# An attention and mixture-of-experts layer: routing weights, row sums, zero fills, weight loads and first maxima moved

## The edit

The zero fills of xd and the loads of the first four experts' weights are issued by SyncE, between the stores of the first steps, and no longer by ScalarE. The request for unit 0's maxima goes out before the stores of the last three steps, and the wait for all those stores moves to where their rows are read; TensorE waits for the last result at unit 0's first weighted sum. The routing weights are computed behind the last expert step. All row sums are computed in the output part, whose products rotate over four banks of PSUM where they had two.

```diff
 sync:
+            sp.wait_ge(s_mem, 1)
+            for q in range(4):
+                k0, k1 = XTILES * q // 4, XTILES * (q + 1) // 4
+                sp.dma_start(xd[TOK + k0 * P:TOK + k1 * P, :]..., zero...).then_inc(s_zero, 16)
+            for e in range(RING):
+                load_expert(e)
+                store_y(e, e % 2)
-            with sp.Fori(0, (NT - 4) // 2) as i:
+            with sp.Fori(0, (NT - 4 - RING) // 2) as i:
                 for h in range(2):
-                    store_y(i * 2 + h, h)
+                    store_y(i * 2 + (RING + h), h)
...
             store_max(0)
-            for n in (NF - 4, NF - 3, NF - 2, NF - 1):
-                store_y(n, n % 2)
-            for h in range(2):
-                sp.wait_ge(f_ys[h], YS_ALL[h])
+            store_y(NF - 4, (NF - 4) % 2)
             load_max(0)
             store_max(1)
+            for n in (NF - 3, NF - 2, NF - 1):
+                store_y(n, n % 2)
...
                 if lu == UNITS // 2 + 2:
+                    for h in range(2):
+                        sp.wait_ge(f_ys[h], YS_ALL[h])
                     for t in range(4):
                         load_rows(t)
 scalar:
             for h in range(2):
                 act.wait_ge(a_qst[h], 16 + 48 * (NT // 2))
-            for q in range(4):
-                ...
-                act.dma_start(xd[TOK + k0 * P:TOK + k1 * P, :]..., zero...).then_inc(s_zero, 16)
             tanh(0, 0)
...
                 act_step(n, n % 2)
-                load_expert(n - 1)
 vector:
             ev_y(NF - 1, (NF - 1) % 2)
+            route_weights()
...
-                if lu == UNITS - 2:
-                    route_weights()
-                    dve.wait_ge(s_bias, 16)
-                    rows_sum(0)
-                    rows_sum(1)
+            dve.wait_ge(s_bias, 16)
             for t in range(NT):
...
-                if t >= 2:
-                    rows_sum(t)
+                rows_sum(t)
...
-                V.tensor_tensor(fb[:, t % 2, :], fx[:, t % 4, :], bank[t % 2][:, 0:D], ALU.add)...
+                V.tensor_tensor(fb[:, t % 2, :], fx[:, t % 4, :], bank[t % 4][:, 0:D], ALU.add)...
 tensor, weighted():
                     pe.wait_ge(t_v[lu // 4 % 2], lu // 8 * 16 + 16)
+                    if lu == 0:
+                        pe.wait_ge(f_ye, NF)
 tensor:
-            pe.wait_ge(f_ye, NF)
             pe.wait_ge(t_red, 32)
...
-                if t >= 2:
-                    pe.wait_ge(o_done, t - 1)
+                if t == 0:
+                    pe.wait_ge(t_red, 16 * UNITS)
+                if t >= 4:
+                    pe.wait_ge(o_done, t - 3)
                 for c in range(PAIRS):
-                    last = mm(bank[h][:, 0:D], ct[t][:, c, :], wo[:, c, :], ...)
+                    last = mm(bank[t % 4][:, 0:D], ct[t][:, c, :], wo[:, c, :], ...)
```

More of the change, by code:

```diff
@@ L308, in store_y, with load_expert @@
                 sp.dma_start(yd[ds(n * P, P), :], y_sb[:, h, :]).then_inc(f_ys[h], 16)
-            with sp.Fori(0, (NT - 4) // 2) as i:
+            def load_expert(e):
+                o = e * 2 * WS + WS
+                sp.dma_start(big[:, o:o + GU].rearrange("p (k n) -> p k n", k=KC),
+                              exp_gu[e].rearrange("(k p) n -> p k n", p=P)).then_inc(s_wexp[e], 16)
+                sp.dma_start(big[:, o + GU:o + WS].rearrange("p (k n) -> p k n", k=IC),
+                              exp_dn[e].rearrange("(k p) n -> p k n", p=P)).then_inc(s_wexp[e], 16)
+            sp.wait_ge(s_mem, 1)
+            for q in range(4):
+                k0, k1 = XTILES * q // 4, XTILES * (q + 1) // 4
+                sp.dma_start(xd[TOK + k0 * P:TOK + k1 * P, :].rearrange("(k p) d -> p k d", p=P),
+                              zero[:, :].unsqueeze(1).to_broadcast([P, k1 - k0, D])).then_inc(s_zero, 16)
+            for e in range(RING):
+                load_expert(e)
+                store_y(e, e % 2)
+            with sp.Fori(0, (NT - 4 - RING) // 2) as i:
                 for h in range(2):
-                    store_y(i * 2 + h, h)
+                    store_y(i * 2 + (RING + h), h)
             store_y(NT - 4, 0)
@@ L537, in _ @@
         def _(act):
[L539 to L544, removed]
             for h in range(2):
@@ L621, in _ @@
                 act.wait_ge(a_qst[h], 16 + 48 * (NT // 2))
-            for q in range(4):
-                k0, k1 = XTILES * q // 4, XTILES * (q + 1) // 4
-                act.dma_start(xd[TOK + k0 * P:TOK + k1 * P, :].rearrange("(k p) d -> p k d", p=P),
-                              zero[:, :].unsqueeze(1).to_broadcast([P, k1 - k0, D])).then_inc(s_zero, 16)
             tanh(0, 0)
@@ L1029, in _ @@
                 dve.wait_ge(o_st[t % 2], 16 * (t // 2 + 1))
-                V.tensor_tensor(fb[:, t % 2, :], fx[:, t % 4, :], bank[t % 2][:, 0:D], ALU.add).then_inc(o_done, 1)
+                V.tensor_tensor(fb[:, t % 2, :], fx[:, t % 4, :], bank[t % 4][:, 0:D], ALU.add).then_inc(o_done, 1)
         @block.tensor
@@ L1285, in _ @@
             for t in range(NT):
-                h = t % 2
                 if t == LATE:
@@ L1289, in _ @@
                 pe.wait_ge(o_ct[t], 16)
-                if t >= 2:
-                    pe.wait_ge(o_done, t - 1)
+                if t == 0:
+                    pe.wait_ge(t_red, 16 * UNITS)
+                if t >= 4:
+                    pe.wait_ge(o_done, t - 3)
                 for c in range(PAIRS):
-                    last = mm(bank[h][:, 0:D], ct[t][:, c, :], wo[:, c, :], start=c == 0, stop=c == PAIRS - 1)
+                    last = mm(bank[t % 4][:, 0:D], ct[t][:, c, :], wo[:, c, :], start=c == 0, stop=c == PAIRS - 1)
                 last.then_inc(o_mm, 1)
```

## The computation

```python
xn = layernorm(x)
# attention: 16 query heads of 16 columns, 4 key/value heads, values of 64 columns
qkv = xn @ W_attn;  q, k = rope(q), rope(k)
probs = softmax(q @ k.T / 4.0)
attn = (probs @ v).reshape(B, L, 1024) @ W_out + b_out
# experts: 8 of 256 -> 512 -> 256, the best 2 for each row, and a base expert for all rows
p = softmax(xn @ gate_w);  w, idx = top_k(p, 2);  w = w / w.sum()
y_e = (silu(g) * u) @ expert_down[e]          # g, u = halves of xn @ expert_gate_up[e]
out = x + attn + sum(w_e * y_e) + base_y
```

## The kernel as it stood

| what | before |
|---|---|
| median of three runs | 974.76 us (974.38 to 974.93) |
| profiled execution: its own time | 974.66 us |
| profiled execution: span | 972.8 us |
| TensorE busy | 895.7 us (92%) |
| GpSimd busy | 624.1 us (64%) |
| share of the chain that ended last: TensorE, VectorE, issue, DMA | 81%, 5%, 5%, 4% |
| DMA busy share, 12 us stretches from 48 to 108 us | 0.93, 0.96, 0.90, 0.87, 0.84 (264 to 292 GB/s) |
| TensorE busy, 411 to 874 us (attention) | 459.23 of 463 us |
| TensorE busy, 874 to 914 us | 27.32 of 40 us |
| TensorE busy, 914 to 972 us (output part) | 56.06 of 58 us |

### Its profile

How to read it: one execution, slowest core, us unless ns; L and a number is a source line. 1 busy time by engine, 2 the same in 40 slices (tenths; PEclk the granted TensorE clock), 3 DMA queues, 4 the chain that set the end, 5 groups by cost and what they waited for, 6 DMA issues and landing times.

```text
span 972.8 us, 15462 instructions
## 1 busy us (share of the span) xinstructions
PE 895.7 (92%) x4822; PEld 484.9 (50%) x4823; DVE 639.5 (66%) x994; ACT 440.8 (45%) x723; POOL 624.1 (64%) x344
## 2 busy tenths in 40 slices
PE   3676899999989999799999999999999999998698
PEld 2454788878778777433333333333333333322487
DVE  5855655454535667468777687777778777776465
ACT  1551223222222222266666666666666666665100
POOL 2550279833523000089999999999999999999300
PEclk9997999999989999899999999999999999999799
DMA  6798732133361112212121221112332432100462
GB/s 217 210 269 294 246 132 76 49 113 113 113 178 49 44 39 60 69 36 77 44 72 34 61 67 55 53 52 61 98 105 66 109 91 68 39 30 26 130 208 74
DMA packets 128908, 95.57 MB, mean 98 GB/s; under 512 B 33168, under 2 KB 119440, under 8 KB 128848
## 3 DMA queue, kind: packets, MB, share of 16 engines
q1 hardware_dynamic: 112752, 65.04, 23.2%
q10 hardware_dynamic: 11360, 15.08, 4.6%
q0 software_dynamic: 4736, 14.68, 4.6%
HBM read 55.05 MB, written 39.71 MB: 97 GB/s over the span
## 4 chain that ended last, share of the span: by engine, by line
PE 81%; DVE 5%; issue 5%; DMA 4%; SPq 1%; ACT 1%; POOL 1%; ACTq 1%; POOLq 0%; DVEq 0%
PE ps L1241 26%; PE ps_s L1229 11%; PE ps_f L1098 9%; PE ps L1119 9%; PE ps_f L1220 6%; PE ps_s L1293 6%; PE ps_s L1098 4%; PE ps L1195 3%; PE ps_f L1105 2%; PE ps L1187 2%; DMA xt_in<-xd 2%; DMA kd<-wrk 2%; PE ps L1210 1%; PE ps_s L1080 1%; DVE wts L832 1%
## 5 line engine op out<-in xcount | busy, mean ns | idle before, releaser
L922 DVE TENSOR_REDUCE mpart<-ps_f 128x2 f32<-128x1024 f32 x240 | 288.4, 1211 | 116.0 <-PE ps_f L1220 109.4
L694 ACT ACTIVATE big<-ps_s 128x1024 f32<-128x1024 f32 x256 | 261.7, 1022 | 127.8 <-PE ps_s L1229 111.3
L521 POOL TENSOR_TENSOR big<-big 128x1024 f32<-128x1024 f32 x128 | 298.9, 2368 | 6.5 <-ACT big L694 6.1
L1241 PE MATMUL ps<-big,mid 128*64 128x512 f32 x1024 | 278.4, 622 | 4.0 <-ACT r_eq L669 0.4
L526 POOL TENSOR_TENSOR big<-big 128x1024 f32<-128x1024 f32 x64 | 150.9, 2361 | 122.1 <-ACT big L694 121.9
L1229 PE MATMUL ps_s<-QT_r,KT_r 64*128 64x512 f32 x512 | 128.8, 500 | 16.4 <-ACT big L694 11.3
L1229 PEld LDWEIGHTS ps_s<-QT_r,KT_r 64*128 64x128 f32 x512 | 48.1, 184 | 184.3 <-ACT big L694 160.0
L1241 PEld LDWEIGHTS ps<-big,mid 128*64 128x64 f32 x1024 | 51.9, 135 | 98.3 <-issue 97.4
L1220 PE MATMUL ps_f<-KT_r,QT_r 64*128 64x512 f32 x480 | 95.6, 395 | 0.0
L1098 PE MATMUL ps_f<-big_r,xT_hi 128*128 x232 | 76.8, 412 | 0.0
L1119 PE MATMUL ps<-big_r,wrk_r 128*128 x312 | 62.1, 297 | 6.0 <-issue 2.6
(11 more groups left out here) (156 smaller groups left out, 1314.8 us busy)
## 6 DMA issues: line engine op xcount, KB each, us to landing
qd<-wrk SPq DMA_DIRECT2D x16, 512.0 KB, 3.3
mid<-qd SPq DMA_DIRECT2D x32, 256.0 KB, 3.0
cd<-big SPq DMA_DIRECT2D x32, 256.0 KB, 2.1
big<-cd SPq DMA_DIRECT2D x14, 512.0 KB, 5.2
yd<-wrk SPq DMA_DIRECT2D x55, 128.0 KB, 1.7
xt_in<-xd SPq DMA_DIRECT2D x39, 128.0 KB, 2.0
big<-L_ffn_expert_gate_up ACTq DMA_DIRECT2D x4, 1024.0 KB, 5.1
big<-L_ffn_expert_gate_up POOLq DMA_DIRECT2D x4, 1024.0 KB, 6.3
```

Source lines behind the costliest of these rows:

```text
L521: nc.gpsimd.tensor_tensor(o, o, probs[:, kt, :, :], ALU.add).then_inc(t_add, 1)
L694: nc.scalar.activation(probs[:, kt, :, :], ps_s[:, :].rearrange("p (h q) -> p h q", h=2), ACT.Exp, scale=SCALE).then_inc(t_e, 1)
L922: V.tensor_reduce(mpart[:, v % 2, 4 * qt:4 * qt + 4].rearrange("p (e k) -> p e k", k=2)[:, :, kc], ps_f[kc][:, :].rearrange("p (e k) -> p ...
L1241: last = mm(ps_ctx[e * DV:(e + 1) * DV, :], v_nat[:, lu // 4 % 2, kt, :], probs[:, kt, e, :], start=kt == 0, stop=kt == 7)
```

## Timing with the edit

Change in run time: -2.4%.

The changed kernel takes 950.90 us, the median of four runs (949.19 to 951.38), where the kernel before took 974.57 us on the same chip: a ratio of 0.9755, with a 95% interval of 0.9739 to 0.9771. That is 23.7 us less. The profiled execution took 950.59 us; its span is 948.8 us against 972.8 us.

The account below looks back on a forecast made before the run. The prediction took TensorE to bound the kernel almost everywhere: savings of 6.9, 5 and 11.5 us sum to 23.4 us, less 1.4 us for late stores, giving 22 us less, 952.8 us, with a range of 947 to 960 us.

Parts of the forecast that it names:

- three holes in TensorE's stream: TensorE's idle times of 7.82 us at the start, 3.98 us before the first scores and 10.65 us before the output part; 23.4 us saved.
- the hole at the end: Before the output part, TensorE idles 10.65 us behind VectorE operations ending with GpSimd's adds; 11.5 us saved, slow clock included.
- the maxima: Before the first scores, requesting them some 15 us earlier removes TensorE's 3.98 us idle time and some half-clock time; 5 us saved.
- the fills: Before the second tile, ScalarE's 7.44 us of issuing zero fills starts TensorE 7.82 us late; moving them to SyncE saves 6.9 us.
- the loss taken off for late stores: At the start, the first four tiles' stores queue behind zero fills and weights on one queue; 1.4 us lost.
- both waits: Late in attention, a routing weight takes 11.25 us and the next operation between SBUF operands 5.51 us, ending with GpSimd's adds.
- The row sums' new place: At the output part's start, row sums still wait for GpSimd, but four banks let TensorE run ahead; no separate size.

## Review

### Why the prediction was right

The prediction was 952.8 us, and 950.9 us were measured: 23.7 us gained where 22 us were forecast. It found the three holes in TensorE's stream, and each closed. Of its four terms, the hole at the end and the maxima came out larger than forecast (by 0.5 and 1.4 us), the fills as forecast, and the loss taken off for late stores had the right size for a wrong reason; that the sum lies so near is in part luck.

**The main cause** is the last hole in TensorE's stream, between the last attention units and the output part: 12.0 us, half of the gain. VectorE's operations between two SBUF operands, and the small tensor_scalar of the routing weights, waited for GpSimd's adds in the last units, and the softmax sums, ScalarE's exponentials and TensorE's scores waited behind them. With the two row sums alone put back into the last unit but one, the kernel took 962.56 us; with the same row sums there and GpSimd's adds cut to 8 of 512 columns, 950.14 us, and the addition fell from 11.48 us to 0.43 us. The prediction's reading that these operations end as GpSimd's adds do was thus right. Its size, 11.5 us, was 0.5 us too small.

**The two parts are not equal.** The prediction told of both waits and priced them together. Alone in the old place, the routing weights (11.26 us on VectorE) cost 1.7 us by the ratios, (0.9772 - 0.9755) x 974.57, and the row sums 10.6 us, (0.9864 - 0.9755) x 974.57. The first is inside the noise of the ratios, and TensorE's idle time of 1.67 us in that kernel's trace bears it out. The weights' wait ran beside one of 8.01 us that VectorE had anyway, for the softmax sums of the last unit but one; the row sums waited twice, for two runs of adds (11.48 and 5.30 us). So VectorE turns to the inverse of those softmax sums 8.7 us after it began to scale the context in the changed kernel, 12.6 us with the weights put back, and 20.7 us with the row sums put back.

**The row sums' new place.** The prediction said that they would still wait for GpSimd and that four banks would let TensorE run ahead. The first one takes 7.23 us, and TensorE works through two tiles meanwhile. The banks' own share is small: the first sum into `fb` ended at 898.01 us, and TensorE began the third tile at 897.41 us. With two banks that tile would have waited about 0.6 us, an estimate from these two rows that no run measured.

**The maxima.** The prediction gave 5 us, 3.98 us of idle time and a part of the slow clock. This term was too small: from the last expert product to the fourth scores the changed kernel needs 6.4 us less. With the request alone put back behind the last stores the kernel took 957.19 us, and that stretch grew by 6.4 us again. Of these, 4.1 us are TensorE's idle time. Behind it TensorE ran at half clock (a granted clock of 0.52 from 403.5 to 410 us, 1.2 GHz of 2.4 GHz: four products took 1.97 us, and 1.08 us later), and the other 2.3 us come with that.

**The fills, and the step that failed.** The prediction gave 6.9 us for the fills' issue on ScalarE, and they were there at the second tile, to a tenth. With the fills alone back on ScalarE the kernel took 959.36 us; slower, as that term says, but the issue took longer there than before (10.14 against 7.44 us), so this run does not measure the term. Then the prediction took off 1.4 us, because the first stores would queue behind the fills and the weights. The loss was of that size (6.9 us became 5.5 us at the end of the experts), but that was not its cause. VectorE's copy of a step's result waits for the store of two steps before, and the copies at 103.21, 109.62 and 114.96 us each followed TensorE's product at once.

What the rows show instead is the clock. The lead of VectorE's copies is 6.0 us in the second step (93.73 us, before 99.72 us) and 5.0 us in the third (103.21 us, before 108.25 us): two losses of 0.9 us each, from the 6.9 us of the second tile. The first: VectorE ranks the experts from 77.70 to 83.95 us, and TensorE, now at full clock (2.4 GHz), is through with its products beside that at 81.62 us and stands idle for 3.80 us. After 1.4 us more of products at full clock it runs at half clock (granted 0.50 from 87 to 90 us; two products of 512 columns in 1.06 us at 87.04 us, 0.63 us at 91.01 us). Before, it ran at half clock while that ranking ran (granted 0.50 from 84.8 to 90.2 us), where VectorE was the later of the two, and was back at full clock when the ranking ended. The second: behind an idle time of 2.76 us TensorE runs at half clock at once (0.51 from 100.3 to 103.8 us), and the copy waits for it; before, behind 2.78 us, its products began at full clock at 106.28 us and the clock fell 1.2 us later, with the last of them. At about 285 us 0.4 us came back; what gave them is not shown. All this is read from the traces; no run isolated it. The second loss, TensorE and VectorE, before and after:

```profile
106.28 0.48 PE L1119 MATMUL ps<-QT_r,wrk_r 128*128 128x256 f32 x2 [2.78 <-DVE w_in_r L783]
...
108.25 0.42 DVE L787 COPY wrk<-ps 128x256 f32<-128x256 f32 x1 [1.19 <-PE ps L1119]
```

```profile
100.29 0.68 PE L1118 MATMUL ps<-QT_r,wrk_r 128*128 128x256 f32 x2 [2.76 <-DVE w_in_r L786]
...
103.21 0.42 DVE L790 COPY wrk<-ps 128x256 f32<-128x256 f32 x1 [2.14 <-PE ps L1118]
```

The Trainium skill, page "SBUF — State Buffer", section "Who interferes with whom", says that VectorE instructions with two SBUF inputs contend with GpSimd instructions that read SBUF, that tensor_scalar can too in its two-port modes, and that the second to issue blocks until the first finishes. The kinds agree with this case: tensor_tensor, scalar_tensor_tensor and tensor_scalar waited, while the reciprocal with one input took 0.25 us in the middle of an add. The length does not: the wait lasted through five adds, 11.48 us, to the next break in GpSimd's stream. Nor does the order, as far as the records tell it: the scalar_tensor_tensor that took 5.30 us starts 0.37 us ahead of the adds that it waited for.

### What to carry to other kernels

When a tiny VectorE operation shows a duration of many microseconds, look at when it ends: if that is the end of a run of GpSimd instructions, move it to where GpSimd is idle, or to where its engine may be late. Price such a wait by what it delays, not by its row: a wait of 11.26 us cost 1.7 us, and waits of 11.48 and 5.30 us, one behind the other, cost 10.6 us. Count the slow clock behind a hole as part of the hole, and do not issue long transfers from an engine whose next result TensorE needs.

### What the runs showed of the hardware

- The same addition of 128 x 256 elements on VectorE took 0.42, 5.51, 7.23 and 11.48 us, according to how long GpSimd's adds ran on without a break. A break was 0.16 us of idle time and an indirect transfer of 0.97 us, in which another addition ran at its 0.43 us; which of the two let the first one go is not shown.
- A start ahead of GpSimd's adds did not help: the addition that took 5.51 us starts at 897.90 us by its record, the adds that it waited for at 898.47 us.
- A tensor_tensor with one operand in PSUM (the scaling of the context) took 0.69 us in the middle of such adds, and the reciprocal of one operand 0.25 us.
- The additions that waited ended 0.29 to 0.31 us behind GpSimd's last add; the tensor_scalar ended 0.04 us behind it in the kernel before (897.37 against 897.33 us).
- Four fills, three of 1280 KB and one of 1152 KB, took 7.44, 8.67 or 10.14 us to issue, and the issuing engine did nothing else in that time.
